# Causal mask of a differential-attention kernel: half of each diagonal block masked by four extra contracted rows

### What does this kernel compute?

```python
xn = layernorm(x)                       # x: 4 x 512 x 256
q1, k1, q2, k2, v = split(xn @ Wqkv)    # 16 heads, q and k 8 wide, v 16 wide

def causal_sdpa(q, k, v):
    scores = einsum('bhqd,bhkd->bhqk', q, k) / sqrt(8)
    scores = where(tril(ones((T, T))), scores, -inf)      # T = 512
    return einsum('bhqk,bhkv->bhqv', softmax(scores), v)

diff = causal_sdpa(q1, k1, v) - lam * causal_sdpa(q2, k2, v)
attn = (1 - LAMBDA_INIT) * (diff / rms(diff)) @ Wproj
# ffn: 8 experts of three layers, gelu, top 2 of the gate's softmax
out = x + attn + ffn(xn)
```

### What was edited?

The stack of each head grows from 48 to 52 rows, and the maxima and the -1 rows move behind them. The four new rows stand for the four blocks of 128 positions. In the queries' stack, row b is 1 at the first 64 positions of block b and 0 elsewhere; in the keys' stack, row b is -1e30 at the last 64 positions of block b and 0 elsewhere. Their product adds -1e30 where a query of a block's first half meets a key of its second half. The first of the two masking matmuls (k = 0, the first 64 queries) is therefore 64 instead of 128 columns wide; the second is as wide as before. GpSimd builds the rows once with two memsets and four selects in four partitions, and four DMA transfers put them into all four places of both rings.

```diff
--- before.py
+++ after.py
@@ -67,8 +67,10 @@
     GROUPS = 6
     STACK = GROUPS * HD
 
-    MAX_AT = STACK
-    ROWS = STACK + 2
+
+    BLOCKS = T // P
+    MAX_AT = STACK + BLOCKS
+    ROWS = MAX_AT + 2
     NT = (2 * N) // P + NE - 1
     UNITS = B * HG * 2
     LAMBDA_INIT = 0.8 - 0.6 * math.exp(-0.3)
@@ -167,6 +169,7 @@
         lam_d = in_big(2)
         lam_e = in_big(2)
         minus1 = in_big(2 * T, BF16)
+        block_rows = in_big(2 * 2 * T, BF16).rearrange("p (m c n) -> p m c n", m=2, c=2)
         assert taken[0] <= W12
 
         x_all = sb("x_all", [P, TT, D], F32)
@@ -287,6 +290,7 @@
         rings_set = sem("rings_set")
         minus_in = sem("minus_in")
         halves_in = sem("halves_in")
+        blocks_set = sem("blocks_set")
         unit_in = [sem(f"unit_in{r}") for r in range(4)]
         max_rows = [sem(f"max_rows{r}") for r in range(4)]
         s_ps = sem("s_ps")
@@ -510,7 +514,7 @@
                     sp.wait_ge(slots_ready, 1)
                     sp.wait_ge(xn_saved, 16 * 2)
                     sp.wait_ge(slot_zero, 16)
-                    sp.wait_ge(minus_in, 16 * 2)
+                    sp.wait_ge(minus_in, 16 * 6)
                 if r < 2:
                     half = slice(r * HC // 2, (r + 1) * HC // 2)
                     sp.dma_start(column(w2v, i)[:, half], row(W2.rearrange("e (k p) n -> e p k n", p=P), i)[:, half]
@@ -632,6 +636,26 @@
             for m in (unit64[:, :, :].rearrange("p c n -> p (c n)"), behind[:, :]):
                 pool.dma_start(m[64:P], m[0:64]).then_inc(halves_in, 16)
             pool.memset(vbuf[:, v_words:], 0.0).then_inc(rings_set, 1)
+
+            block = Steps(pool, blocks_set)
+            for m, value in enumerate((1.0, NEG)):
+                block.done(pool.memset(block_rows[0:BLOCKS, m], value))
+            block.wait()
+            for m in range(2):
+                block.done(pool.affine_select(out=block_rows[0:BLOCKS, m], in_=block_rows[0:BLOCKS, m],
+                                              compare_op=ALU.is_ge, fill=0.0, base=-64 * m,
+                                              pattern=[[0, 2], [1, T]], channel_multiplier=-P))
+            block.wait()
+            for m in range(2):
+                block.done(pool.affine_select(out=block_rows[0:BLOCKS, m], in_=block_rows[0:BLOCKS, m],
+                                              compare_op=ALU.is_ge, fill=0.0, base=63 + 64 * m,
+                                              pattern=[[0, 2], [-1, T]], channel_multiplier=P))
+            block.wait()
+            for m, ring in enumerate((q_ring, k_ring)):
+                for h in range(2):
+                    pool.dma_start(ring[64 * h + STACK:64 * h + MAX_AT, :, :, :].rearrange("p r c n -> p r (c n)"),
+                                   block_rows[0:BLOCKS, m].rearrange("p c n -> p (c n)").unsqueeze(1).to_broadcast(
+                                       [BLOCKS, 4, 2 * T])).then_inc(minus_in, 16)
             pool.memset(v_all[:, :, :, :, VD:VW], 1.0).then_inc(rings_set, 1)
             pool.dma_start(slot_rows.rearrange("(p j) c -> p j c", p=P), no_slot).then_inc(slot_zero, 16)
 
@@ -1300,11 +1324,11 @@
                         pe.matmul(pair[:, s, c * w:(c + 1) * w], q_ring[own[s], r, c0 + c, t * P:(t + 1) * P],
                                   k_ring[own[s], r, c0 + c, 0:w], start=(c == 0), stop=False,
                                   skip_group_check=True)
-                for k, width in enumerate((P, 64)):
+                for k in range(2):
                     for s in range(2):
                         o = pair[:, s, 0:heads * w].rearrange("p (c n) -> p c n", c=heads)
-                        mm = pe.matmul(o[:, :, t * P + 64 * k:(t + 1) * P], unit64[halves[s], k, :],
-                                       behind[halves[s], 0:width].unsqueeze(1).to_broadcast([64, heads, width]),
+                        mm = pe.matmul(o[:, :, t * P + 64 * k:t * P + 64 * k + 64], unit64[halves[s], k, :],
+                                       behind[halves[s], 0:64].unsqueeze(1).to_broadcast([64, heads, 64]),
                                        start=False, stop=True, skip_group_check=True)
                 mm.then_inc(s_ps, 1)
```

### What does the profiler show before the change?

The page is one execution under the profiler, slowest core; times in us unless marked ns, Lnnn a source line. Parts: engine busy times, 40 slices in busy tenths (PEclk is TensorE's granted clock), DMA queues, the critical chain, the costliest instruction groups (busy, mean ns, idle before and its releaser), DMA issues.

```text
span 647.9 us, 17503 instructions
## 1 busy us (share of the span) xinstructions
PE 598.1 (92%) x5565; PEld 430.7 (66%) x5566; DVE 388.4 (60%) x618; ACT 347.8 (54%) x890; POOL 323.4 (50%) x478
## 2 busy tenths in 40 slices
PE   5998869999999999999788999999999999999991
PEld 4753324444444444444367999999999999999980
DVE  4847759999999999998854333333333444333320
ACT  1653558888888888888523334434333334434330
POOL 5213546676677766777542253344344443334321
PEclk9998879999999999999899999999999999999996
DMA  6557863423243323334476122111211222122214
GB/s 206 196 157 256 282 183 100 115 66 115 80 131 86 105 82 108 97 98 124 147 250 224 23 43 40 32 32 32 40 32 33 40 40 40 32 32 32 31 18 146
DMA packets 56901, 63.72 MB, mean 98 GB/s; under 512 B 8376, under 2 KB 49032, under 8 KB 56720
## 3 DMA queue, kind: packets, MB, share of 16 engines
q1 hardware_dynamic: 44832, 50.53, 24.8%
q0 software_dynamic: 8704, 10.39, 9.7%
q10 hardware_dynamic: 3344, 2.54, 1.2%
HBM read 40.87 MB, written 24.32 MB: 101 GB/s over the span
## 4 chain that ended last, share of the span: by engine, by line
PE 71%; DVE 12%; DMA 5%; issue 4%; ACT 2%; POOL 2%; SPq 1%; DVEq 1%; POOLq 0%; ACTq 0%
PE pair L1510 31%; PE bank L1532 10%; DVE mx L1004 9%; PE bank L1378 7%; PE bank L1366 4%; PE bank L1325 4%; PE pair L1300 4%; PE pair L1306 2%; ACT shared L875 2%; PE bank L1387 2%; PE bank L1503 1%; DMA slot_rows<-pair_now,at_now 1%; DMA sums<-d_all,token_i 1%; DMA big<-mT 1%; PE bank L1337 1%
## 5 line engine op out<-in xcount | busy, mean ns | idle before, releaser
L1004 DVE TENSOR_REDUCE mx<-pair 128x4 f32<-128x512 f32 (+2 forms) x192 | 192.2, 1041 | 17.8 <-PE pair L1306 15.5
L875 ACT ACTIVATE shared<-bank 128x512 f32<-128x512 f32 (+2 forms) x384 | 180.6, 522 | 37.3 <-PE bank L1366 32.3
L934 ACT ACTIVATE d_all<-pair,b12T 128x128 f32<-128x128 f32 x312 | 89.3, 368 | 158.8 <-PE pair L1510 158.8
L756 POOL DMA_INDIRECT sums<-d_all,token_i x39 | 62.8, 1609 | 156.1 <-DVE d_all L1234 99.0
L711 POOL TENSOR_SCALAR_AFFINE_SELECT shared<-shared 128x512 f32<-128x512 f32 x128 | 82.0, 641 | 62.2 <-ACT shared L875 54.6
L1234 DVE SCALAR_TENSOR_TENSOR d_all<-vbuf,slot_sb,d_all 128x256 f32<-128x256 f32 x39 | 18.9, 485 | 120.0 <-ACT d_all L941 120.0
L1378 PE MATMUL bank<-shared,vbuf 128*32 128x512 f32 (+3 forms) x1024 | 90.3, 447 | 0.4 <-POOL shared L711 0.2
L1366 PE MATMUL bank<-big 50*128 50x256 bf16 (+3 forms) x512 | 68.1, 304 | 10.3 <-DMA big<-mT 5.5
L1532 PE MATMUL bank<-shared,d_all 128*128 x312 | 73.7, 380 | 1.4 <-ACT d_all L934 1.4
L1510 PE MATMUL pair<-d_all,x_all 128*128 128x128 f32 x640 | 74.7, 275 | 0.0
L1510 PEld LDWEIGHTS pair<-d_all,x_all 128*128 128x128 f32 x640 | 73.1, 192 | 0.1
(11 more groups left out here) (183 smaller groups left out, 747.6 us busy)
## 6 DMA issues: line engine op xcount, KB each, us to landing
big<-in_L_ffn_W SPq DMA_DIRECT2D x20, 512.0 KB, 3.7
big<-q_stack SPq DMA_DIRECT2D x64, 96.0 KB, 2.4
big<-k_stack SPq DMA_DIRECT2D x64, 96.0 KB, 2.4
shared<-in_L_ffn_W SPq DMA_DIRECT2D x8, 512.0 KB, 6.2
q_stack<-big SPq DMA_DIRECT2D x8, 384.0 KB, 3.3
k_stack<-big SPq DMA_DIRECT2D x8, 384.0 KB, 3.2
x_all<-in_L_attn_x SPq DMA_DIRECT2D x4, 512.0 KB, 9.1
q_stack<-big SPq DMA_DIRECT2D x8, 256.0 KB, 3.1
```

What stands on the lines that cost most here:

```text
L756: pool.indirect_dma_start(out=sums, out_offset=bass.IndirectOffsetOnAxis(ap=token_i[:, j:j + 1], axis=0), in_=ybuf[:, j % 2, :], in_offset ...
L875: act.activation(pt[kb][:, 2 * h + c0:2 * h + c0 + heads, :], src, ACT.Exp, scale=SCALE).then_inc(exp_done, 1)
L934: ins = act.activation(hT[layer][:, q, c, :], bank[2 * layer + q][:, c * P:(c + 1) * P], ACT.Gelu, bias=b12T[:, bass.ds((layer * NE + e) * ...
L1004: dve.tensor_reduce(top[:, :, c0:c0 + heads, t], src, X, ALU.max).then_inc(s_read, 1)
```

### How long did it take before?

| | us |
|---|---|
| median of 3 runs | 648.62 (647.71 to 652.42) |
| the profiled execution | 649.88 |
| its span | 647.9 |
| PE busy | 598.1 |
| DVE busy | 388.4 |
| ACT busy | 347.8 |
| POOL busy | 323.4 |

### What happened to the run time?

New time over old: 1.0078, so slower.

| | before | after |
|---|---|---|
| median, us (20 runs each) | 649.04 (647.57 to 653.21) | 654.72 (650.0 to 657.3) |
| the profiled execution, us | 649.88 | 655.96 |
| its span, us | 647.9 | 654.0 |
| PE busy, us | 598.1 | 595.6 |
| POOL busy, us | 323.4 | 330.4 |

The ratio is 1.0078 with a 95% interval of 1.0064 to 1.0092: the kernel became slower by about 5 us (the means lie 5.0 us apart, the medians 5.7), where 645.2 us had been forecast.

A forecast was written before the change was run, and what follows sets the result against it. It took TensorE and VectorE as both nearly full in 32 attention units. TensorE alone would give 7.5 us, masking's chain share 3.8 us; about 3.4 us was kept, nothing added for contracted rows or setup: 645.2 us, range 641.8 to 649.0.

The forecast's parts named there:

- that nearly fits; a slip of some tenths is absorbed before the units begin: Setup before the attention units: about 9 us of new GpSimd work nearly fits its 9.12 us of idle time.
- GpSimd's new setup: Early in the kernel: four selects about 1.1 us each, two transfers 1.43 us, memsets some 1.8 us; about 9 us in all.
- The size of the gain: Attention loop: a third of masking's 0.35 us a unit on the chain, 0.12 us, or 3.8 us in 32 units; 3.4 kept.
- VectorE close behind: Attention units: VectorE's work is unchanged and nearly full, so about 3.4 us of the 3.8 us gain is kept.
- The four added contracted rows: Scores and transposed scores: four more contracted rows leave the streamed columns alone, so nothing is added for them.
- The masking matmuls' time on the chain: Attention loop: masking holds 4.7% of the chain; its time follows 192 columns before and 128 after, a third less.
- The strongest way to a slower kernel: Setup: GpSimd's work overruns its gap or slows VectorE's layer norm; units start 5 us later, 652 us; no chance of its own.
- The chance of 0.83 for a change within 1%: Whole kernel: 0.83 for a time within 1%, beside 0.12 for faster and 0.05 for slower by over 1%.

### Why was the prediction wrong?

The prediction was 645.2 us, 3.4 us faster than the kernel before, with a range of 641.8 to 649.0 us. The kernel after took 654.72 us.

**The step that failed: "that nearly fits; a slip of some tenths is absorbed before the units begin".** The prediction added up GpSimd's new setup (two memsets, four selects, four transfers: about 9 us) and laid it into the 9.12 us in which GpSimd had idled. The sum was right: from 9.57 to 18.35 us, 8.8 us, and GpSimd again idled for 6.08 us before its next work. What the sum put at nothing is the work of the other engines in that gap. VectorE scales the rows of the layer norm there, on the path to TensorE's first projection, and such an operation that meets a select of GpSimd does not end before the select has ended. Two selects and the first row operation, from the timeline of the kernel after in windows of 0.65 us and less (start, length):

```profile
12.51 1.04 POOL L645 TENSOR_SCALAR_AFFINE_SELECT big<-big 4x1024 bf16<-4x1024 bf16 x1
12.60 1.10 DVE L1011 TENSOR_SCALAR big<-x_all,big 128x256 f32<-128x256 f32 x1
...
13.62 1.04 POOL L650 TENSOR_SCALAR_AFFINE_SELECT big<-big 4x1024 bf16<-4x1024 bf16 x1
```

The select ends at 13.55 us and the row operation at 13.70 us, and the next select starts at 13.62 us and holds up the next row. The next two row operations end likewise, each about 0.15 us behind a select (14.80 and 15.85 us, the selects at 14.66 and 15.70), and the fourth, behind the last select, takes 0.40 us. The selects touch four partitions, the row operations all 128, and that helps nothing.

The sign of it stood in the trace of the kernel before. There one operation on 128 x 4 elements took 0.17 us at one place and 1.01 us at another, where it met a subtraction of GpSimd:

```profile
14.63 0.17 DVE L974 TENSOR_SCALAR big<-big 128x4 f32<-128x4 f32 x1
19.72 1.15 POOL L640 TENSOR_TENSOR big<-big 128x512 bf16<-128x512 f32 x1 [9.12 <-ACT big L805]
19.89 1.01 DVE L974 TENSOR_SCALAR big<-big 128x4 f32<-128x4 f32 x1
```

The main cause of the measured outcome is this: GpSimd's four selects of 1024 columns hold up VectorE's layer norm of the first batch (four row operations take 3.58 us instead of 1.38, the operation ahead of them 0.94 instead of 0.16), TensorE's first projection starts 3.48 us late (0.33 us of it from the new memsets, which hold up an earlier operation on 128 x 4 elements, 1.17 us instead of 0.79), and since TensorE has idled meanwhile it gets a granted clock of 0.59 and 0.72 in the next ten microseconds instead of 1.00, so that 16 matmuls take 9.32 us instead of 7.11. Together 5.7 us. Three runs show it:

- With the four selects cut into sixteen of 256 columns, in the same place, the four row operations took 1.67 us, the first projection started at 15.37 us (14.81 us before, 18.29 us in the kernel after), and the kernel took 1.0001 (0.9982 to 1.0021) times the time before, instead of 1.0078.
- With 26 more warm-up transposes, so that TensorE had work through the first part of its wait, the row operations stayed late and the 16 matmuls took 7.10 us; the ratio fell to 1.0043 (1.0020 to 1.0066). What it kept of the loss does not lie in the setup in its profile: the last maxima returned at 306.88 us, as before (306.90), and the time was lost at the start of the experts, for a reason that stays open.
- With the first masking matmul 128 columns wide again and all the rest of the change in place, the maxima of the first unit returned as late (71.08 us, 70.70 in the kernel after, 64.53 before), a unit took 7.41 us as before (7.40), and the ratio was 1.0106 (1.0077 to 1.0135). The loss is in the setup, not in the loop.

In a fourth run GpSimd built the rows after the layer norm. The first projection started at 14.66 us again, as before, but TensorE then waited 3.09 us for the rows ahead of the first scores, its granted clock was 0.76 in the five microseconds from 45 us, and the ratio was 1.0036.

The Trainium skill, page "SBUF — State Buffer", section "Who interferes with whom", has the rule: VectorE and GpSimd share a pair of memory ports, which is locked for a whole instruction; a VectorE operation in a two-port mode, which tensor_scalar can enter, contends with GpSimd, a tensor_tensor with both inputs in SBUF contends with a GpSimd instruction that reads SBUF and not with one that only writes, and an operation with one SBUF input outside those modes does not contend. The traces agree where they can be compared: the tensor_scalar rows and the 4-column tensor_tensor waited for the selects; during the memsets, which only write, a tensor_scalar waited (1.17 us) and two tensor_tensors did not (0.16 us each, at 11.03 and 11.22 us); and four batch-norm statistics took 1.39 us in the midst of the cut selects (13.54 us, selects until 17.53 us) and 1.40 us before. Which mode the row operations ran in, no trace shows.

**The size of the gain was too large.** The prediction took a third of the masking's share of the chain of waits, 0.12 us a unit, and 3.4 us in all. Measured over twenty units at the full clock, a unit went from 7.40 to 7.33 us, 0.07 us less; with the masks widened again it was 7.41 us. In 32 units that is 2.4 us. The share of the chain did fall by a third, but the maxima on VectorE took over: between 160 and 205 us they held 29.9% of the chain before and 41.0% after. The prediction had seen VectorE close behind and took off 0.4 us of 3.8 us for it; 1.4 us would have been right. With 2.4 us in its place the sum would still have given a faster kernel, so this term is not what turned the outcome.

**Not all of the gain reached the end.** From the fifth return of the maxima to the last, the loop took 199.47 us before and 198.77 us after, only 0.7 us less where 27 units at 0.07 us make 1.9 us. In the kernel after, the step from the return at 297.18 us to that at 305.46 us took 8.28 us (7.31 us for the same step before), and over its first part the chain waits for GpSimd's scatter of slots, from 294.55 to 298.91 us:

```profile
294.55 4.36 DMA slot_rows<-pair_now,at_now
```

Three such transfers between 285 and 310 us landed after 2.1, 2.2 and 4.4 us. No run varied this, so why it took twice as long here stays open; with the selects cut in four three such waits lie on the chain inside the loop (98, 216 and 289 us), and before only one (112 us). The kernel with the cut selects has the faster loop and hardly a later start, and yet only equalled the time before: its loop gained 1.0 us between the same returns (198.48 us), and from the last return to the end its profiled execution took 343.8 us against 341.0 before. Of these 2.8 us, 1.4 lie ahead of the first gather of the experts' rows and 0.8 in the wait for it. The change does not touch that part, and the difference is not explained.

**What was right.** The four added contracted rows cost nothing that shows (7.41 us a unit with wide masks and the rows, 7.40 us before). The masking matmuls' time on the chain fell by a third (4.7% to 3.0%). The strongest way to a slower kernel was named: GpSimd's new work overruns its gap or slows the layer norm on VectorE, the first units start 5 us later, and the time is 652 us. Its second half is what happened, 6.17 us at the first unit and 654.72 us in all; no overrun was needed. It was given no chance of its own (0.05 stood for slower by over 1%), and it was left out of the sum although it was written down beside it. The chance of 0.83 for a change within 1% came true (0.78% slower), but by the wrong way: it had been given for a small gain.

### What carries over to other kernels?

Idle time of an engine is room for its own work only; before putting GpSimd instructions into it, look at which VectorE operations stand in the same microseconds on the critical path, and compare their length with that of one GpSimd instruction. If the two must meet, cut GpSimd's work into short instructions (four of 0.39 us instead of one of 1.02 us took back the loss of 5 us here), and keep TensorE busy through a wait, since a late input is paid for twice when its clock has fallen. A saving on an engine that is nearly tied with another can be worth less than its share of the chain: here 0.07 of 0.12 us a unit.

### What did the hardware show that was not expected?

- A select on 4 partitions by 1024 columns, 1.04 us long, stretched a 128 x 256 row operation from 0.35 to about 1.1 us, and one on 128 x 4 elements from 0.16 to 0.94 us. The same work in selects of 256 columns (0.39 us each) left the row operation at 0.42 us. The two cases follow one pattern: among selects, one row operation is done for each select, about 0.15 us behind its end (12.41 us behind 12.26, 13.70 behind 13.55). So the length of one select sets the pace, and once a select is about as short as the row operation there is little left to lose. A select of 256 columns takes more than a quarter of one of 1024 (0.39 against 0.26 us); by an estimate from these two, some 0.17 us of each do not go to columns.
- Idle pieces of TensorE of 2.38, 0.67, 0.61 and 1.27 us with a few short transposes between them brought the granted clock to 0.59 in the next stretch (15 to 20 us), between the levels of 1.2 and 2.4 GHz as a mean. With the first two of them filled by more transposes and the pieces of 0.61 and 1.27 us left it stayed at 1.00. The Trainium skill, page "TensorE: Matmul & The Clock Gate", section "What's actually happening", says that the throttled state is the default and activity releases it, which agrees with both.
